# Scoring sixteen heads with two 64-row matmuls, and an attention tail in another order

## The chip, the cores and the metric

One core of one Trainium2 chip runs the whole program. The metric is the device time of one execution in microseconds, the median of several runs.

## What is computed

Four transformer layers work on x (4 x 512 tokens of 128 features). Each adds a gated cross-attention over a context of 77 tokens and then a gated feed-forward block:

```python
x = x + tanh(g_xattn[l]) * xattn_l(layernorm(x), ctx)
x = x + tanh(g_ffn[l]) * ffn_l(layernorm(x))

# attention of the first layer: 16 heads of 8 features
q = split_heads(query @ Wq + bq); k = ...; v = ...
attn = softmax(q k^T / sqrt(8)); ctx = attn v; return ctx @ Wo + bo

# feed-forward of the first layer (the second: silu, F = 352, a sigmoid gate on the routed input)
shared = (gelu(x @ w1s) * (x @ w2s)) @ w3s
idx = argmax(x @ Wg)            # one of 8 experts for each token
final = the same with W1[idx], W2[idx], W3[idx]
return shared + final
```

The third layer has 16 heads of 64 features and a dense block, the fourth 8 heads and 16 experts, two for each token. All is in 32-bit floats. Text here counts layers from 1; the code counts `l` from 0.

## The kernel before

The program is written engine by engine: every engine has its own list of instructions, and semaphores order them. A layer is cut into phases (keys, attention, shared part 0, routed, shared part 1, ...); most end with a barrier of all engines, but the attention of layers 1 and 2 runs into the shared phase without one.

*Attention.* The 2048 tokens are 16 tiles of 128. A tile's 16 heads are two units of 8 heads, 8 x 77 = 616 score columns. The keys are laid out so that one product gives all heads of a unit: `keys` holds for each head a copy of K^T (features in the partitions) that is zero outside that head's 8 partitions. So `score` multiplies `qT` (128 x 128, the stationary operand) by 2 x 308 columns for each unit and leaves them in two PSUM banks; units 0 and 1 have banks 0-1 and 2-3. VectorE (`shift`) takes the row maximum and subtracts it, ScalarE (`exps`) exponentiates, TensorE transposes the 616 columns in five pieces (`transpose_probs`), ScalarE copies them out (`probs_copy`), TensorE multiplies by the values (`attend`), VectorE divides by the sums (`scale_out`), TensorE transposes (`out_transpose`), ScalarE copies (`out_copy`), TensorE projects (`project`), VectorE updates x and takes its statistics (`new_x`, `tile_stats`), and GpSimd makes the reciprocal standard deviation (`tile_rstd`). The order of these steps for tile t, t+1 and t+2 within one iteration is written out by hand for each engine; each engine runs its list strictly in order. TensorE's list for one iteration: transposes of (t, 0), normalised x of t+2, `attend` (t-1, 1), queries of t+2, `score` (t+1, 1), transposes of (t, 1), `out_transpose` t-1, `attend` (t, 0), `project` t-1, `score` (t+2, 0). From tile 4 on two more steps ride along: the second layer norm of tile t-4 is transposed (line 751) and its 8 router logits are computed (line 705). In layer 1 GpSimd also folds a butterfly in 18 half stages between its own steps.

*The tail.* When tile 15 is through, the logits of tiles 12 to 15 are still to be made. `routes_tail` (TensorE) and `routes` (VectorE) do that and turn the logits into positions: maximum, one-hot rows (`hots_ready`), prefix sums on TensorE (`rank_psum`), positions (`pos_ready`). Then GpSimd scatters the 16 tiles (line 2073). Meanwhile the shared expert's block runs over token groups of 512: `up(g, c)` (lines 929, 930: two products of 512 columns for each 128 hidden features), ScalarE's activation (line 1267), VectorE's product `gate_hid` (line 1786), `down` (line 944). `up` number j waits for `gate_hid` number j-2, since they share PSUM banks. Layer 1 has four chunks c for each group, layer 2 three. In layer 2 ScalarE also scales the rows before they are scattered (`gate_rows`).

Of the kernel before, what the change touches and what calls it, by code (L numbers as in the profile page):

```python
# [90 lines left out]
def flamingo_kernel(nc, d, out):  # L91
# [5 lines left out]
    with ctx:  # L97
# [23 lines left out]
        heads16 = sb("heads16", 8)  # L121
        row_head = sb("row_head", NC * HG)
# [70 lines left out]
        def bank(n, a=0, b=BANK, parts=P):  # L193
# [20 lines left out]
            "combined", "down_moved", "router_in", "nmr_ready", "xn2_ready", "rT_psum", "rT_sbuf", "gated")}  # L214
# [411 lines left out]
        def _(pe):  # L626
# [80 lines left out]
            def attention_phase(l, z):  # L707
# [16 lines left out]
                def score(t, h, k, kt, first_two):  # L724
# [15 lines left out]
                    last.then_inc(s["scores_psum"], 1)  # L740

# [69 lines left out]
                if l == 3:  # L811
                    normalised(2, 0)
                    score(0, 0, 0, 0, True)
                    score(1, 0, 1, 1, True)
                else:
                    score(0, 0, 0, 0, True)
                    score(0, 1, 1, 0, True)
                    score(1, 0, 0, 1, False)

                def body(i):  # L820
                    for k in range(2):
                        t = 2 * i + k
                        start = isinstance(t, int) and t == 0
                        if l == 3:
# [19 lines left out]
                            if exists(t - 2, TILES):  # L844
                                project(t - 2)
                        else:
# [36 lines left out]
                else:  # L883
                    attend(last, 1, 1, False)
                    if l != 2:
# [63 lines left out]
            def shared_phase(kind, part, l, z):  # L949
# [4 lines left out]
                for g in groups:  # L954
                    for c in range(len(chunks(FFN[l]["F"]))):
                        if not (kind == "shared" and part == 0 and g == 0 and c < 3):
                            up(g, c)
# [4 lines left out]
            def routes_tail(l, z, up):  # L962
# [7 lines left out]
                if l == 0:  # L970
                    pe.wait_ge(s["loaded_rest"], 16 * len(rest_loads))
                else:
                    pe.wait_ge(s["experts_loaded"], 16 * len(next_experts[0]))
                pe.wait_ge(s["scores_shifted"], z["scores_shifted"])
                up(0, 0)
# [7 lines left out]
                up(0, 1)  # L983
                up(0, 2)
# [61 lines left out]
            for no, (kind, l, sub) in enumerate(phases):  # L1046
# [3 lines left out]
                elif kind == "attention":  # L1050
                    attention_phase(l, z)
# [11 lines left out]
        def _(act):  # L1063
# [7 lines left out]
            def keys_phase(l, z):  # L1071
# [30 lines left out]
                n, sel = (8, heads16) if l == 3 else (16, heads8)  # L1102
# [13 lines left out]
            def attention_phase(l, z):  # L1116
# [62 lines left out]
                def body(i):  # L1179
                    for k in range(2):  # L1180
                        t = 2 * i + k
                        if l == 3:
# [5 lines left out]
                            if exists(t + 3, TILES):  # L1188
                                normalised(t + 3, 1 - k)
                        else:  # L1190
# [54 lines left out]
            def shared_phase(kind, part, l, z, no):  # L1245
# [4 lines left out]
                if tail:  # L1250
                    act.wait_ge(s["rT_psum"], z["rT_psum"] + 1)
                    run(xnT_of[l][:, (TILES - 4) * P:(TILES - 1) * P], bank(5, P, 4 * P), ACT.Copy).then_inc(s["rT_sbuf"], 1)
                    second_norm(l, TILES - 1, at[no - 1])
                    act.wait_ge(s["rT_psum"], z["rT_psum"] + 2)
                    run(xnT_of[l][:, (TILES - 1) * P:TILES * P], bank(5, P, 2 * P), ACT.Copy).then_inc(s["rT_sbuf"], 1)
                for g in groups:
                    for c, (c0, cn) in enumerate(cs):
# [3 lines left out]
                        if tail and l == 1 and j >= 2 and 4 * (j - 2) < TILES:  # L1261
                            if j == 2:
                                gate(l)
                            for t in range(4 * (j - 2), 4 * (j - 1)):
# [3 lines left out]
                            .then_inc(s["hid_ready" if kind == "dense" else "act_ready"], 1)  # L1268
                        if kind == "shared" and part == 1 and l == 0:
# [58 lines left out]
        def _(dve):  # L1328
# [72 lines left out]
            def keys_phase(l, z, before):  # L1401
# [30 lines left out]
                if l == 0:  # L1432
                    dve.wait_ge(s["outs_in"], 16 * len(out_loads))
# [22 lines left out]
                n, sel = (8, heads16) if l == 3 else (16, heads8)  # L1456
# [27 lines left out]
            def attention_phase(l, z):  # L1484
# [88 lines left out]
                def body(i):  # L1573
                    for k in range(2):
                        t = 2 * i + k
                        early = isinstance(t, int)
                        if l == 3:
# [8 lines left out]
                            if exists(t + 3, TILES):  # L1586
                                normalised(t + 3, 1 - k, False)
                        else:
# [120 lines left out]
            def routes(l, z, gate_hid):  # L1709
# [26 lines left out]
                gate_hid(0)  # L1736
# [3 lines left out]
                gate_hid(1)  # L1740
# [19 lines left out]
            def shared_phase(kind, part, l, z):  # L1760
# [29 lines left out]
                if tail:  # L1790
                    routes(l, z, lambda c: gate_hid(0, c))
# [345 lines left out]
```

## Time and profile before

| | us |
|---|---|
| median of 3 runs | 924.07 (922.67 to 929.5) |
| the profiled execution: its time | 930.35 |
| the profiled execution: its span | 928.5 |
| TensorE / VectorE / ScalarE / GpSimd busy in it | 752 / 533 / 448 / 425 |
| mean granted TensorE clock | 0.91 |

A 32-bit matmul of the program is two instructions (two loads of weights, two matmuls) in the trace, a transpose is one. Matmuls are pipelined: the time that one takes from the stream is the distance from its start to the next one's start, not its own duration. The profiled execution took 1.9 us more than its span.

### The profile page before, as it was taken

What the parts mean: (1) busy time and instruction counts of PE and PEld (TensorE: products, weight loads), DVE (VectorE), ACT (ScalarE), POOL (GpSimd) and SP (SyncE); (2) the same over time, 40 slices, a digit from 0 to 9 for tenths busy, and PEclk for the clock granted to TensorE, in tenths of its full rate; (3) what the DMA queues carried; (4) which work ended last, traced back from release to release, by engine and by line L of the source; (5) the groups of instructions that cost most, each with busy time, mean ns of one, the idle gap of its engine ahead of it and who ended that gap; (6) DMA issues with size and microseconds to landing.
All of it is one profiled execution on the core that took longest, in us unless ns stands there. A gap on an engine that the chain in (4) does not pass through costs nothing. (4 is left out here: it accounts for less than half of the span.)

```text
span 928.5 us, 16365 instructions
## 1 busy us (share of the span) xinstructions
PE 751.7 (81%) x4974; PEld 623.1 (67%) x4975; DVE 533.4 (57%) x1466; ACT 448.3 (48%) x1434; POOL 424.8 (46%) x603
## 2 busy tenths in 40 slices
PE   5799998799973999987998969999695998409940
PEld 4588884599952888855887747777374787308940
DVE  5477653356554899953443657776334476673524
ACT  4566652133341566662343359999332676104520
POOL 2576763379674456416001525555341022075255
PEclk9999998999996999999899979999797799658975
DMA  9951207134260000021111130000501000015632
GB/s 284 262 164 47 67 3 241 43 129 136 62 151 13 1 1 1 1 92 52 49 54 40 55 104 1 1 2 1 165 3 30 1 1 2 0 51 175 171 111 82
DMA packets 91958, 66.18 MB, mean 71 GB/s; under 512 B 21220, under 2 KB 82822, under 8 KB 91894
## 3 DMA queue, kind: packets, MB, share of 16 engines
q1 hardware_dynamic: 82500, 45.64, 17.8%
q0 software_dynamic: 6992, 18.63, 6.2%
q10 hardware_dynamic: 2402, 1.12, 0.4%
q8 instruction: 33, 0.54, 0.2%
q14 instruction: 31, 0.25, 0.1%
HBM read 46.02 MB, written 16.81 MB: 68 GB/s over the span
## 5 line engine op out<-in xcount | busy, mean ns | idle before, releaser
L1150 ACT ACTIVATE probsT<-psum 128x640 f32<-128x640 f32 x112 | 88.8, 792 | 64.5 <-PE psum L753 64.3
L739 PE MATMUL psum<-keys,qT 128*128 128x308 f32 x320 | 102.9, 448 | 3.8 <-DVE probs L1522 2.0
L1959 POOL DMA_INDIRECT xn_all<-sorted_out,pos x48 | 48.7, 1014 | 103.8 <-DMA sorted_out<-y_out 70.1
L1805 DVE TENSOR_TENSOR hid<-hid,psum 128x256 f32<-128x256 f32 (+1 forms) x88 | 42.2, 502 | 88.5 <-ACT hid L1287 88.5
L2073 POOL DMA_INDIRECT sorted_in<-xn_all,pos x64 | 62.4, 974 | 59.3 <-DVE pos L1681 19.8
L1016 PE MATMUL psum<-xnT,region_r 128*128 128x128 f32 (+1 forms) x672 | 87.6, 285 | 0.7 <-DVE region_r L1812 0.5
L1016 PEld LDWEIGHTS psum<-xnT,region_r 128*128 128x128 f32 (+1 forms) x672 | 82.9, 197 | 1.7 <-issue 0.9
L1287 ACT ACTIVATE hid<-psum 128x256 f32<-128x256 f32 (+1 forms) x88 | 37.0, 448 | 82.1 <-PE psum L1016 82.1
L1144 ACT ACTIVATE probs<-psum,row_max 128x77 f32<-128x77 f32 x256 | 72.9, 478 | 4.3 <-DVE row_max L1509 4.3
L739 PEld LDWEIGHTS psum<-keys,qT 128*128 128x128 f32 x320 | 58.5, 202 | 19.1 <-issue 6.2
L1520 DVE TENSOR_REDUCE row_max<-psum 128x8 f32<-128x616 f32 x64 | 51.1, 799 | 24.8 <-PE psum L739 21.9
L779 PE MATMUL psum<-region_a,probsT 128*128 128x72 f32 (+1 forms) x480 | 62.9, 279 | 0.6 <-DVE x L1370 0.6
L779 PEld LDWEIGHTS psum<-region_a,probsT 128*128 128x128 f32 x480 | 59.0, 194 | 1.2 <-DVE x L1370 1.1
L1966 POOL COPY mean_var<-tile_mv 128x1 f32<-128x1 f32 x48 | 9.3, 193 | 96.5 <-DVE tile_mv L1366 96.5
L1967 POOL TENSOR_SCALAR tile_var<-tile_mv 128x1 f32<-128x1 f32 x80 | 17.8, 222 | 77.7 <-DVE tile_mv L1366 77.3
L753 PE MATMUL psum<-ident,probs 128*128 128x128 f32 x320 | 48.6, 285 | 2.9 <-POOL probs L2045 2.0
L753 PEld LDWEIGHTS psum<-ident,probs 128*128 128x128 f32 x320 | 38.5, 146 | 17.0 <-POOL probs L2045 9.6
L1969 POOL TENSOR_TENSOR rstd<-tile_var,minus_half 128x1 f32<-128x1 f32 x80 | 45.8, 572 | 6.7
L2021 POOL TENSOR_TENSOR region_a<-region_c,region_a 128x1232 f32<-128x1232 f32 x16 | 41.3, 2584 | 10.3 <-DVE psum L1517 8.7
L1509 DVE TENSOR_REDUCE row_max<-psum 128x8 f32<-128x616 f32 x48 | 38.4, 799 | 12.2 <-PE psum L739 11.1
L739 PE MATMUL psum<-keys,xnT 128*128 128x308 f32 x128 | 42.2, 457 | 3.1 <-ACT probs L1144 2.7
L1144 ACT ACTIVATE region_c<-psum,row_max 128x77 f32<-128x77 f32 x128 | 43.9, 619 | 0.0
(292 smaller groups left out, 1933.3 us busy)
## 6 DMA issues: line engine op xcount, KB each, us to landing
region_b<-in_L_ffn_up_weights POOLq DMA_DIRECT2D x9, 512.0 KB, 4.1
keys<-in_L_ffn_down_weights POOLq DMA_DIRECT2D x9, 512.0 KB, 4.1
region_a<-in_L_ffn_W SPq DMA_DIRECT2D x2, 2048.0 KB
sorted_in<-y_out SPq DMA_DIRECT2D x2, 2048.0 KB, 13.8
region_c<-sorted_in SPq DMA_DIRECT2D x16, 256.0 KB, 2.8
sorted_out<-region_c SPq DMA_DIRECT2D x16, 256.0 KB, 2.4
xin<-sorted_in SPq DMA_DIRECT2D x48, 64.0 KB, 1.8
sorted_out<-y_out SPq DMA_DIRECT2D x48, 64.0 KB, 1.6
```

The costliest lines, as they stand in the source:

```text
L739: last = mm(o, q[:, :], keys[:, at_k:at_k + UW // 2], start=True, stop=True)
L753: last = tr(psum[:, TRANSPOSED + i * P:TRANSPOSED + (i + 1) * P], P_SLOTS[l][k][:, c:c + P], ident[:, :])
L779: last = mm(bank(OUT, h * w, (h + 1) * w), pT, values[l][:, ds(b * (units * NC * w) + (h * NC + i) * w, w)], start=i == 0, stop=i == NC - 1)
L1016: last = mm(bank(2 * w + k, (i * C + c) * P, (i * C + c + 1) * P, parts=cn), up_now[k][:, (2 * i + w) * F + c0:(2 * i + w) * F + c0 + cn], ...
L1144: last = run(P_SLOTS[l][k][:, i * SK:(i + 1) * SK], bank(2 * (k % 2) + i // 4, (i % 4) * SK, (i % 4 + 1) * SK), ACT.Exp, bias=row_max[k][: ...
L1150: last = run(probsT[k][:, :], psum[:, TRANSPOSED:TRANSPOSED + TW], ACT.Copy)
L1520: nc.vector.reduce_max(row_max[p][:, :].rearrange("p (a h) -> p a h", a=2), src, AX.X).then_inc(s["row_max_done"], 1)
L1805: last = tt(hid[k][0:parts, a:b], hid[k][0:parts, a:b], bank(2 + k, a, b, parts=parts), ALU.mult)
L1959: pool.indirect_dma_start((keys if c else xn_all)[:, t * D:(t + 1) * D], None, sorted_out[l][c], bass.IndirectOffsetOnAxis(ap=pos[c][:, t: ...
L1969: tt(rstd[:, ds(t, 1)], tile_var[k][:, :], minus_half[:, 0:1], ALU.pow).then_inc(s["rstd_ready"], 1)
L2021: tt(bias1_masked[t % 2].rearrange("p (h k) -> p h k", k=SK), bias1[:, q * 2 * UW:(q + 1) * 2 * UW].rearrange("p (h k) -> p h k", k=SK), m ...
L2073: pool.indirect_dma_start(sorted_in[c], bass.IndirectOffsetOnAxis(ap=pos[c][:, t:t + 1], axis=0), xn_all[:, t * D:(t + 1) * D], None).then ...
```

## The change

In layer 1 the keys of head i (partitions 8i to 8i+7) and of head i+8 (64 partitions further) share the same 77 columns: `half_heads` is the sum of the two masks, and `keys` has 8 x 77 columns for each batch row instead of 16 x 77. A unit's scores are then a product over 64 partitions, 0 to 63 for unit 0 and 64 to 127 for unit 1; the four products of a tile are issued together, unit 0 and unit 1 in turn, once both units of the tile before have been shifted. The order of TensorE's, ScalarE's and VectorE's lists of layer 1 follows. In the tail of layers 1 and 2 the first `up` comes ahead of the last output transpose, the layer-norm rows of tiles 13 and 14 ahead of the last `out_copy`, `up(0, 1)` ahead of the last four tiles' logits, the first two `gate_hid` ahead of `routes` instead of within it, and in layer 1 `up(0, 3)` ahead of the prefix sums too.

```diff
+        half_heads = sb("half_heads", HG)
...
+            def first_shared_up(l, no):
...
+                shared_steps("shared", 0, l, z)[0](0, 0)
...
+                def scores_of_both(t):
+
+                    pe.wait_ge(s["qT_sbuf"], z["qT_sbuf"] + t + 1)
+                    if t:
+                        pe.wait_ge(s["scores_shifted"], z["scores_shifted"] + 2 * t)
+                    at_k = t // QT * UW
+                    for half in range(2):
+                        for h in range(2):
+                            rows_h = slice(64 * h, 64 * h + 64)
+                            last = mm(bank(2 * h + half, 0, UW // 2), qT[t % 2][rows_h, :],
+                                      keys[rows_h, at_k + half * (UW // 2):at_k + (half + 1) * (UW // 2)], start=True, stop=True)
+                            if half:
+                                last.then_inc(s["scores_psum"], 1)
...
+                        elif l == 0:
+                            transpose_probs(t, 0, 2 * k, start)
+                            if exists(t - 2, TILES):
+                                project(t - 2)
+                            if exists(t + 1, TILES):
+                                scores_of_both(t + 1)
+                            if exists(t + 2, TILES):
+                                if exists(t - 2, TILES):
+                                    new_x_read(t - 2)
+                                normalised(t + 2, k)
+                            if exists(t - 1, TILES):
+                                attend(t - 1, 1, 1, False)
+                            if exists(t + 2, TILES):
+                                queries(t + 2, k)
+                            transpose_probs(t, 1, 2 * k + 1, False)
+                            attend(t, 0, 0, start)
...
+                                out_transpose(t - 1, 1 - k)
...
+                    if l == 0:
+                        project(last - 1)
                     attend(last, 1, 1, False)
+                    if l in STREAMED:
+                        first_shared_up(l, no + 1)
...
-                up(0, 0)
+                up(0, 1)
                 pe.wait_ge(s["rT_sbuf"], z["rT_sbuf"] + 1)
...
-                up(0, 1)
-                up(0, 2)
+                for c in range(2, len(chunks(FFN[l]["F"]))):
+                    up(0, c)
```

ScalarE and VectorE:

```diff
+                        elif l == 0:
+                            probs_copy(t, 0, 0)
+                            if exists(t + 2, TILES):
+                                normalised(t + 2, k)
+                                queries(t + 2, k)
+                            if exists(t + 1, TILES):
+                                exps(t + 1, 0, 2 - 2 * k)
+                            probs_copy(t, 1, 1)
...
+                            if exists(t - 1, TILES):
+                                out_copy(t - 1)
+                            if exists(t + 1, TILES):
+                                exps(t + 1, 1, 3 - 2 * k)
...
-                if l != 2:
-                    out_copy(TILES - 1)
                 if l in STREAMED:
                     second_norm(l, TILES - 3, z)
                     second_norm(l, TILES - 2, z)
+                if l != 2:
+                    out_copy(TILES - 1)
...
+                        if tail and j == 0:
+                            act.wait_ge(s["rT_psum"], z["rT_psum"] + 1)
...
+                        if tail and j == 1:
+                            second_norm(l, TILES - 1, at[no - 1])
...
+                    dve.wait_ge(s["keys_in"], 16 * len(key_loads))
+                    tt(half_heads[:, :], heads8[:, 0:HG], heads8[:, HG:2 * HG], ALU.add).then_inc(s["half_heads_set"], 1)
+                    dve.wait_ge(s["half_heads_set"], 1)
...
+                        elif l == 0:
+                            if exists(t - 2, TILES):
+                                new_x(t - 2, k)
+                            if exists(t + 1, TILES):
+                                shift(t + 1, 0, 2 - 2 * k, early and t == 0)
+                            if exists(t - 1, TILES):
+                                scale_out(t - 1, 1 - k)
+                            if exists(t + 1, TILES):
+                                shift(t + 1, 1, 3 - 2 * k, early and t == 0)
...
-                gate_hid(1)
+                gate_hid(2)
...
+                    gate_hid(0, 0)
+                    gate_hid(0, 1)
                     routes(l, z, lambda c: gate_hid(0, c))
```

In layer 2's tail ScalarE's `gate` and the four batches of `gate_rows` now stand ahead of activations 3 to 6 instead of 2 to 5.

## Rows read from the trace of the kernel before

**Rows 1.** Windows by stage; after the span: busy us (x count) of each engine

```profile
core 0: us, PE busy (x) PEld busy (x) DVE busy (x) ACT busy (x) POOL busy (x), PEclk, DMA share, GB/s
58.50:124.00 65.50, 65.50 (x471) 58.10 (x469) 45.63 (x119) 41.90 (x100) 46.90 (x82) 1.00 0.15 50
...
135.00:149.50 14.50, 11.61 (x34) 5.36 (x34) 6.82 (x27) 5.78 (x11) 2.03 (x6) 0.88 0.55 188
149.50:180.10 30.60, 26.60 (x128) 17.36 (x128) 9.81 (x18) 4.97 (x9) 15.51 (x16) 0.94 0.39 110
```

**Rows 2.** Timeline (start us, duration us) of TensorE, one tile of layer 1

```profile
74.02 1.20 PE L739 MATMUL psum<-keys,qT 128*128 128x308 f32 x4
75.06 0.71 PE L753 MATMUL psum<-ident,probs 128*128 128x128 f32 x5
...
75.86 1.31 PE L779 MATMUL psum<-region_b,probsT 128*128 128x72 f32 x10
77.01 0.43 PE L793 MATMUL psum<-wo,outT 128*128 128x128 f32 x2
77.28 1.20 PE L739 MATMUL psum<-keys,qT 128*128 128x308 f32 x4
...
80.59 1.20 PE L739 MATMUL psum<-keys,qT 128*128 128x308 f32 x4
```

**Rows 3.** Timeline of TensorE in layer 3's keys phase

```profile
514.94 8.46 PE L674 MATMUL psum<-ctxT,region_a 128*128 128x308 f32 x32
...
526.24 0.44 PE L687 MATMUL psum<-brow,ones_row 1*77 1x128 f32 x2
526.61 2.61 PE L688 MATMUL psum<-region_a,region_c 64*77 64x128 f32 x32
...
539.48 1.31 PE L700 MATMUL psum<-region_c,region_a 64*128 64x308 f32 x8 [1.33 <-DVE keys L1425]
```

**Rows 4.** Timeline of VectorE over the same tile as rows 2

```profile
77.48 0.35 DVE L1370 SCALAR_TENSOR_TENSOR x<-psum,tanh_g,x 128x128 f32<-128x128 f32 x1 [0.59 <-PE psum L793]
...
78.52 0.80 DVE L1520 TENSOR_REDUCE row_max<-psum 128x8 f32<-128x616 f32 x1
...
79.36 0.80 DVE L1522 TENSOR_TENSOR probs<-psum,row_max 128x616 f32<-128x616 f32 x1
...
80.36 0.26 DVE L1547 RECIPROCAL out_inv<-psum 128x16 f32<-128x16 f32 x1 [0.20 <-PE psum L779]
...
80.65 0.29 DVE L1551 TENSOR_TENSOR out_n<-psum,out_inv 128x128 f32<-128x128 f32 x1
```

**Rows 5.** Timeline, first tiles: one VectorE key block, TensorE's first transposes of tiles 0 to 2

```profile
16.12 1.43 DVE L1460 TENSOR_TENSOR keys<-kT,heads 128x1232 f32<-128x1232 f32 x1
...
34.49 0.71 PE L753 MATMUL psum<-ident,probs 128*128 128x128 f32 x5
...
40.39 0.71 PE L753 MATMUL psum<-ident,region_c 128*128 128x128 f32 x5
...
46.47 0.71 PE L753 MATMUL psum<-ident,probs 128*128 128x128 f32 x5
```

**Rows 6.** Timeline, layer 1's tail: last scores, projection 14, logits, ranks, gate

```profile
126.05 1.25 PE L739 MATMUL psum<-keys,qT 128*128 128x308 f32 x4
...
133.50 0.43 PE L793 MATMUL psum<-wo,outT 128*128 128x128 f32 x2
...
142.47 0.19 DVE L1729 COPY region_r<-psum 128x32 f32<-128x32 f32 x1 [4.60 <-PE psum L705]
...
147.28 0.29 DVE L1744 TENSOR_TENSOR region_r<-psum,rc_step 128x128 f32<-128x128 f32 x1 [1.16 <-PE psum L989]
...
151.33 2.08 PE L929 MATMUL psum<-region_c,region_a 128*128 128x512 f32 x2 [2.27 <-DVE keys L1786]
```

**Rows 7.** Timeline of GpSimd in layer 2's tail: first and last of 16 scatters

```profile
418.14 1.12 POOL L2073 DMA_INDIRECT sorted_in<-xn_all,pos  x1 [9.60 <-ACT xn_all L1235]
...
437.24 0.96 POOL L2073 DMA_INDIRECT sorted_in<-xn_all,pos  x1 [0.30 <-issue]
```

More of the change, by code:

```diff
@@ L955, in shared_phase @@
                     for c in range(len(chunks(FFN[l]["F"]))):
-                        if not (kind == "shared" and part == 0 and g == 0 and c < 3):
+                        if not (kind == "shared" and part == 0 and g == 0):
                             up(g, c)
@@ L1189, in body @@
                                 normalised(t + 3, 1 - k)
+                        elif l == 0:
+                            probs_copy(t, 0, 0)
+                            if exists(t + 2, TILES):
+                                normalised(t + 2, k)
[3 more added lines that the diff above has]
+                            probs_copy(t, 1, 1)
+                            if exists(t + 3, TILES):
+                                layer_norm(t + 3, 1 - k)
+                            if exists(t - 3, TILES):
+                                second_norm(l, t - 3, z)
+                            if exists(t - 1, TILES):
+                                out_copy(t - 1)
+                            if exists(t + 1, TILES):
+                                exps(t + 1, 1, 3 - 2 * k)
                         else:
@@ L1249, in shared_phase @@
                 tail = kind == "shared" and part == 0
[L1250 to L1255, printed above, removed]
                 for g in groups:
@@ L1260, in shared_phase @@
                         h = ((n % 2) * C + c) * 512
-                        if tail and l == 1 and j >= 2 and 4 * (j - 2) < TILES:
-                            if j == 2:
+                        if tail and l == 1 and 3 <= j < 7:
+                            if j == 3:
                                 gate(l)
-                            for t in range(4 * (j - 2), 4 * (j - 1)):
+                            for t in range(4 * (j - 3), 4 * (j - 2)):
                                 gate_rows(t)
@@ L1268, in shared_phase @@
                             .then_inc(s["hid_ready" if kind == "dense" else "act_ready"], 1)
+                        if tail and j == 0:
+                            act.wait_ge(s["rT_psum"], z["rT_psum"] + 1)
+                            run(xnT_of[l][:, (TILES - 4) * P:(TILES - 1) * P], bank(5, P, 4 * P), ACT.Copy).then_inc(s["rT_sbuf"], 1)
+                        if tail and j == 1:
+                            second_norm(l, TILES - 1, at[no - 1])
+                            act.wait_ge(s["rT_psum"], z["rT_psum"] + 2)
+                            run(xnT_of[l][:, (TILES - 1) * P:TILES * P], bank(5, P, 2 * P), ACT.Copy).then_inc(s["rT_sbuf"], 1)
                         if kind == "shared" and part == 1 and l == 0:
@@ L1793, in shared_phase @@
                     for c in range(C):
-                        if kind != "dense" and not (tail and g == 0 and c < 2):
+                        if kind != "dense" and not (tail and g == 0 and c < 3):
                             gate_hid(g, c)
```

28 lines of the change are left out of this document (17 added, 11 removed).

## The prediction

> **What bounds the kernel now.** I read the windows by stage first, then the timeline of one tile, engine by engine. In the steady part of layer 1's attention TensorE is busy 65.50 of 65.50 us, VectorE 45.63, ScalarE 41.90 and GpSimd 46.90 [rows 1]. That "busy" is pipelined durations, so it needs the timeline: one tile lasts 80.59 - 74.02 = 6.57 us, and the groups of TensorE's list follow one another with no gap [rows 2]. TensorE is the bound there, VectorE has work for 45.63/65.50 x 6.57 = 4.6 us a tile, ScalarE 4.2, GpSimd 4.7. The scores of one unit take 75.06 - 74.02 = 1.04 us of the stream for 4 instructions, 0.26 each, so 2.08 us of the 6.57 [rows 2]. In the shared phase behind it TensorE is the bound as well (26.60 of 30.60 us, the 16 scatters 15.51) [rows 1]. So work taken from TensorE in these stages is time, until another engine or a wait comes next.
>
> **Part 1: scores over 64 partitions.** The same product exists in the kernel before, in layer 3's keys phase: line 700 multiplies 64 x 128 by 64 x 308, with partitions 0-63 and 64-127 in turn and a bank for each. Eight instructions take 1.31 us with the last one's own duration; the full-height product next to it has 32 in 8.46 [rows 3]. A 308-column matmul lasts about 0.42 from start to end (line 674: 8.46 - 31 x 0.26 = 0.40), so the distance is (1.31 - 0.42)/7 = 0.127 us against 0.26. Two half-height products do run side by side in this kernel. A tile's scores are then 8 x 0.127 = 1.02 us instead of 2.08.
>
> What it adds is a change of array height twice a tile. The trace has such changes only between 1 and 64 partitions: line 687's two instructions start at 526.24, its second one at 526.24 + 0.44 - 0.27 = 526.41, and line 688 starts at 526.61, 0.20 later where 0.11 is the normal distance for 128 columns [rows 3]. I take 0.09 for each change, 0.18 a tile. The bounds are 0 and 0.30 each (a load of weights and the end of the running matmul in full). TensorE's own sum: 6.57 - 2.08 + 1.02 + 0.18 = 5.69 us.
>
> By the Trainium skill (TensorEngine Tiling, Key Properties) a change of tiling mode drains the TensorE. If a change cost a whole drain, as an estimate the 0.42 us of a 308-column matmul less its 0.26, it would be 0.16 each and the sum 0.14 more a tile; the row shows less, but for another pair of heights.
>
> **Part 2: the loop between TensorE and VectorE.** All four score banks now belong to one tile, and the new order puts `attend` (t, 0) right behind things that VectorE must give it. I follow one tile from the start P of a `project`. The scores start at P + 0.27 + 0.09 = P + 0.36 (77.28 - 77.01 [rows 2]). VectorE's `new_x` starts at P + 0.47 and ends 1.04 later, at P + 1.51 (77.48 to 78.52 [rows 2, 4]); unit 0's scores are there at P + 0.36 + 5 x 0.127 + 0.42 = P + 1.41, just before. `shift` takes 1.64 (78.52 to 79.36 + 0.80), `scale_out` 0.58 (80.36 to 80.65 + 0.29) [rows 4]: with 0.03 between them P + 3.76. TensorE in the meantime has scores, a transpose, `attend` 1.15, queries 0.27 and five transposes and is free at about P + 3.55, so it waits 0.25 for `out_scaled`, a wait it did not have. Then two logit instructions, `attend` 1.15 (77.01 - 75.86), the output transpose and six transposes at 0.10 each (eight such instructions took 75.86 - 75.06 = 0.80) [rows 2]: the next P is at 3.80 + 1.15 + 0.90 = 5.85 us. The queue behind that wait is all of TensorE's list; VectorE goes on with unit 1's `shift` meanwhile. ScalarE's 4.2 us and GpSimd's 4.7 fit into 5.85, and the butterfly's double half stages have two tiles of slack. So a streamed tile goes from 6.57 to 5.85, 0.72 saved, 10 tiles (4 to 13): **7.2 us**, between 3.7 (6.2 us: changes at 0.30) and 10.7 (5.5 us: changes at 0, wait hidden).
>
> **Part 3: start and end of the attention.** Tiles 2 and 3 have no logits; they go from 6.08 (46.47 - 40.39 [rows 5]) to 5.4-5.5: **1.2 us**. Tiles 0 and 1 took 46.47 - 34.49 = 11.98 [rows 5]; followed through the new order with the durations above, 4.4 + 5.5 = 9.9: **2.0**. VectorE's key blocks have half the columns, so the first is 0.7 shorter; it stands ahead of the copies that TensorE's value products wait for, and the added sum of the masks takes back some 0.15: **0.55** (0 to 0.7). ScalarE's eight dropped key copies end long before anything needs them: nothing. The last two tiles had no next scores to make already before: from the last scores to `project` 14 there were 7.45 us [rows 6]; in the new order the last scores are those of both units, and behind them stand two tiles' `attend`s with two waits for `scale_out`: 9.55. Against a steady tile's saving that gives back **1.4** (0 to 2).
>
> **Part 4: layer 1's tail.** Measured from `project` 14 (133.50 [rows 6]). Before, VectorE gets the last logits at +8.97, the ranks at +13.78, and TensorE goes on with group 1 at +17.83, with 8 `up`s left. After: `attend` 15, then `up(0, 0)` (four instructions of 512 columns, 4 x 0.26 x 512/308 = 1.72 us) ahead of the last output transpose, which is 0.9 later than it could be; in return `up(0, 0)` no longer stands between `second_norm` 15 and its transpose. ScalarE has the activation and its load of tables there, ahead of the copy of the router rows: logits at +8.35. `gate_hid` 0 is out of the chain (by its 512 columns some 0.66, where 616 take 0.80 [rows 4]) and the ranks no longer stand behind an `up` that waits for `gate_hid`: +12.15. One `up` more is done when `routes` ends. Together 1.63 (13.78 - 12.15) + 1.72 (the `up`) = **3.35** (1 to 5). The granted clock was 0.88 in this stage and 0.94 in the next [rows 1]; I take no gain from it.
>
> **Part 5: layer 2's tail.** The same edits, but here the phase ends with GpSimd: 16 scatters from 418.14 to 437.24 + 0.96 [rows 7]. They start with the positions. `up(0, 0)` and the activation ahead of the router rows make the logits about 1.2 later, the gates taken out of the chain give 1.7 back: **0.6** (-1 to +2). The gated rows are scaled in batches of four, and GpSimd needs one batch in 4 x (437.24 - 418.14)/15 = 5.1 us; I take them as ready in time, also one activation later. Layer 2's attention itself is not touched.
>
> **Sum.** 0.55 + 2.0 + 1.2 + 7.2 - 1.4 + 3.35 + 0.6 = 13.5 us. The profiled execution took 930.35 (span 928.5), which would become 916.9. Its time is 6.3 above the median; on the median 924.07 - 13.5 = **910.6**.
>
> **Rivals.** (a) *The loop takes it.* VectorE's 4.6 us of work a tile now lies partly in series with the scores, since no unit can be scored while the other is shifted. If the waits between the engines are 0.4-0.5 us longer than my sum, a tile takes 6.3 and the ten tiles give 2.7; with less at the ends and tails the whole is 4 to 8 us: about 918. For it: three chains of nearly equal length (5.69, 5.85, ScalarE's close behind). Against: the distances are from rows and contain their semaphores. The Trainium skill (TensorEngine Tiling, PSUM Bottleneck) says that tiling speeds up TensorE but not the emptying of PSUM; by the rows VectorE's sum is under mine.
>
> (b) *Slower: the half-height products do not run side by side when their weights are two halves of one `qT`, and each change of height costs a whole matmul, 0.42.* Then a tile is 4.49 + 2.08 + 0.84 = 7.4 us, +0.84 over 14 tiles = 12 slower, less 4 of the tails: about 932. It decides from the point where a tile's scores with their changes cost more than 2.08 + 4/14 = 2.4 us, since the tails give 4 us. Against it stand line 700's rows, which have the same shapes [rows 3].
>
> (c) *The tails lose.* The later output transpose and the table load ahead of the router rows cost 2 us in each layer and only the scores gain: about 915 to 917.
>
> (d) *Better:* changes of height are free and the wait for `out_scaled` is hidden: 5.5 a tile and 5 us from layer 1's tail: about 904.
>
> **How the numbers follow.** Forecast 0.50, (a) 0.20, (b) 0.05, (c) 0.10, (d) 0.15. The forecast's own range is 907 to 914. The range 903 to 920 takes in (c), (d) and most of (a), and leaves out (b) and the worst of (a). One per cent is 9.2 us, about what a measurement of this kernel can tell from no change: faster by more than that is below 914.8, which the forecast, (d) and a small part of (c) give: 0.73; within it 0.22; slower 0.05.
>
> **What would show it.** In the profile after: line 739's scores of layer 1 as 64*128 64x308, 8 of them in about 1.02 us of stream plus 0.3; tiles 5.85 apart and TensorE idle 0.25 before `attend` (t, 0), put down to VectorE's out_n; layer 1's attention ending about 10 us earlier; ranks 12 us behind `project` 14; layer 2's first scatter half a microsecond earlier relative to its own `project` 14. I am wrong if the 8 instructions take near 2 us, if the tiles stand above 6.2, or if what layer 1 gains is lost in a later stage (a phase that waits for a load whose time is fixed, or TensorE's clock at its 1.2 GHz level in a stage where it was at 2.4).

## The result and the profile after

Median 920.23 us against 924.53 in the same runs; ratio 0.9946, 95% interval 0.9927 to 0.9965. The forecast was 910.6. The gain is 4.3 us (5.0 by the ratio) instead of 13.5. The profiled span is 924.3 us, 4.2 less than before, so the two profiles can account for the difference. By stretch, before and after: start to the first scores 29.07 and 28.30; first scores to `project` 14 of layer 1 104.43 and 104.68; from there to the first scores of layer 2 160.76 and 157.30; to its `project` 14 108.61 and 109.90; to its first scatter 15.27 and 14.59; the rest 510.36 and 509.53. Layer 1's attention, where I expected 9 us, gave nothing from its first scores on. The tails gave the time that was forecast, but in layer 1 nearly half of it came by way of the clock, which I had left out.

The windows by stage, as in [rows 1]: TensorE is no longer busy all of the time in the steady part, and the granted clock of the tail is 1.00 where it was 0.88.

```profile
58.50:124.00 65.50, 62.45 (x486) 51.79 (x484) 44.71 (x124) 44.26 (x102) 46.90 (x82) 1.00 0.15 49
135.00:149.50 14.50, 11.03 (x39) 5.33 (x38) 9.27 (x31) 6.08 (x11) 2.78 (x6) 1.00 0.61 207
```

Timeline of one tile, TensorE (against [rows 2]), VectorE ([rows 4]) and ScalarE together:

```profile
71.73 0.39 PE L818 MATMUL psum<-wo,outT 128*128 128x128 f32 x2
72.05 1.31 PE L762 MATMUL psum<-keys,qT 64*128 64x308 f32 x8
72.16 0.35 DVE L1435 SCALAR_TENSOR_TENSOR x<-psum,tanh_g,x 128x128 f32<-128x128 f32 x1 [1.53 <-PE psum L818]
...
73.29 0.33 PE L724 MATMUL psum<-ident,xin 128*128 128x128 f32 x1
73.39 0.80 DVE L1588 TENSOR_REDUCE row_max<-psum 128x8 f32<-128x616 f32 x1 [0.33 <-PE psum L762]
...
75.00 0.37 ACT L1176 ACTIVATE qT<-psum,cols 128x128 f32<-128x128 f32 x1 [1.06 <-PE psum L730]
...
75.22 0.29 DVE L1619 TENSOR_TENSOR out_n<-psum,out_inv 128x128 f32<-128x128 f32 x1
75.26 0.71 ACT L1184 ACTIVATE region_c<-region_c 128x616 f32<-128x616 f32 x1
...
75.66 0.36 PE L706 MATMUL psum<-router_w,region_c 128*128 128x8 f32 x2 [0.15 <-DVE out_n L1619]
75.87 0.69 ACT L1198 ACTIVATE probsT<-psum 128x640 f32<-128x640 f32 x1
75.87 1.31 PE L804 MATMUL psum<-region_b,probsT 128*128 128x72 f32 x10
...
76.45 0.49 ACT L1210 ACTIVATE xin<-x,minus_mean,rstd 128x128 f32<-128x128 f32 x1
...
76.84 0.48 ACT L1286 ACTIVATE xn_all<-x,minus_mean,rstd 128x128 f32<-128x128 f32 x1
77.02 0.27 PE L811 MATMUL psum<-ident,out_n 128*128 128x128 f32 x1
...
77.47 0.30 PE L776 MATMUL psum<-ident,xn_all 128*128 128x128 f32 x1 [0.17 <-ACT xn_all L1286]
...
78.15 0.39 PE L818 MATMUL psum<-wo,outT 128*128 128x128 f32 x2
...
78.47 0.53 PE L762 MATMUL psum<-keys,qT 64*128 64x308 f32 x2
```

The tile lasts 78.47 - 72.05 = 6.42 us (6.57 before, 5.85 forecast). The scores themselves are as forecast: 8 in (1.31 - 0.42)/7 = 0.127 us each. Read TensorE's gaps against the next row: L811 starts at 77.02 and needs 0.11, but L776 comes at 77.47. It waits for `xn_all`, the second norm, and that is the last of five ScalarE steps in a row (75.00 to 77.32) which only began when the queries came from TensorE. This is a loop through ScalarE that my sum did not have.

The start (against [rows 5]), timeline of TensorE. The scores at 28.30 take 2.43 for 8 where they take 1.31 later; the granted clock is 0.50, which is the 1.2 GHz level, up to 37.7 us, and behind the first scores TensorE stands idle 2.97 us:

```profile
28.30 2.43 PE L762 MATMUL psum<-keys,qT 64*128 64x308 f32 x8 [0.46 <-ACT qT L1176]
33.69 1.33 PE L778 MATMUL psum<-ident,probs 128*128 128x128 f32 x5 [2.97 <-ACT probs L1184]
34.95 2.42 PE L762 MATMUL psum<-keys,qT 64*128 64x308 f32 x8
...
46.05 0.71 PE L778 MATMUL psum<-ident,probs 128*128 128x128 f32 x5
```

End of the attention and tail (against [rows 6]), timeline of TensorE and VectorE:

```profile
123.01 1.31 PE L762 MATMUL psum<-keys,qT 64*128 64x308 f32 x8
...
132.98 0.49 PE L818 MATMUL psum<-wo,outT 128*128 128x128 f32 x2 [0.37 <-ACT outT L1205]
...
149.20 1.12 PE L982 MATMUL psum<-region_c,region_a 128*128 128x512 f32 x2 [2.27 <-DVE keys L1862]
```

```profile
141.50 0.19 DVE L1806 COPY region_r<-psum 128x32 f32<-128x32 f32 x1 [0.83 <-PE psum L706]
145.16 0.29 DVE L1820 TENSOR_TENSOR region_r<-psum,rc_step 128x128 f32<-128x128 f32 x1 [0.53 <-PE psum L1037]
```

Layer 2's scatters (against [rows 7]) start at 414.77 and end at 433.88 + 0.95.

### The profile page after: what moved, and what is told of

It reads as the page before. It is cut to its first block and busy times, and to the rows that moved or that the text cites. A ratio compares the mean times of both kernels' runs of the same rounds, so it can differ in the third digit from the quotient of the medians.

```text
span 924.3 us, 16342 instructions
## 1 busy us (share of the span) xinstructions
PE 742.0 (80%) x4974; PEld 610.8 (66%) x4975; DVE 529.6 (57%) x1467; ACT 446.8 (48%) x1426; POOL 423.6 (46%) x603
## 5 line engine op out<-in xcount | busy, mean ns | idle before, releaser
L750 PE MATMUL psum<-keys,qT 128*128 128x308 f32 x192 | 62.7, 455 | 2.4 <-DVE probs L1590 1.1
L778 PEld LDWEIGHTS psum<-ident,probs 128*128 128x128 f32 x320 | 37.7, 145 | 18.0 <-POOL probs L2123 9.6
L1435 DVE SCALAR_TENSOR_TENSOR x<-psum,tanh_g,x 128x128 f32<-128x128 f32 x64 | 22.2, 347 | 39.2 <-PE psum L818 30.8
```

Source lines behind the costliest of these rows:

```text
L750: last = mm(o, q[:, :], keys[:, at_k:at_k + UW // 2], start=True, stop=True)
L778: last = tr(psum[:, TRANSPOSED + i * P:TRANSPOSED + (i + 1) * P], P_SLOTS[l][k][:, c:c + P], ident[:, :])
```

## Experiments

"Stretch A" is the time from layer 1's first scores to its `project` 14, free of the start, which scatters: the first scores come at 25.0 to 29.1 us in the 16 profiles.

| kernel | ratio to before (95%) | streamed tile | stretch A |
|---|---|---|---|
| before | 1 | 6.57 | 104.43 |
| the change | 0.9946 (0.9927 to 0.9965) | 6.42 | 104.68 |
| tails_only | 0.9977 (0.9951 to 1.0003) | 6.57 | 104.92 |
| scores_only | 0.9961 (0.9939 to 0.9984) | 6.42 | 104.70 |
| act_order | 0.9902 (0.9869 to 0.9935) | 6.06 | 103.63 |
| warm | 0.9901 (0.9871 to 0.9931) | 6.42 | 104.63 |
| combo | 0.9851 (0.9806 to 0.9896) | 6.06 | 99.44 |
| combo_old_tails | 0.9917 (0.9886 to 0.9947) | 6.06 | 99.61 |
| up_later | 1.0003 (0.9971 to 1.0034) | 6.42 | 105.95 |
| order_only | 1.0059 (1.0032 to 1.0086) | 7.10 | 112.66 |
| unpaired | one run | 6.42 | 104.74 |
| same_rows | one run | 7.45 | 122.78 |
| warm2 | 1.0030 (1.0007 to 1.0053) | 6.42 | 104.53 |
| combo_warm2 | 0.9953 (0.9928 to 0.9978) | 6.06 | 99.63 |
| hold | 0.9919 (0.9890 to 0.9948) | 6.42 | 107.47 |
| combo_hold | 0.9847 (0.9814 to 0.9880) | 6.06 | 99.38 |

Within stretch A the part from the first `project` to `project` 14 hardly depends on the clock at the start, and the same program repeats there within 0.05 us: 88.34 in before and in tails_only, 86.38 to 86.43 in the seven kernels with the change's attention and its lists, 82.49 to 82.54 in the five with ScalarE's new list, 94.77 in order_only, 99.27 in same_rows.

**tails_only.** Edit: the branches `elif l == 0` of the attention taken out, 16-head keys again.

> The kernel before with the reordered tails alone; layer 1's attention and its 16-head keys as before. My reading of the two traces: of the 4.2 us that the change gained, the tails brought 3.3 us (layer 1) + 0.7 us (layer 2), and the half-height scores 0.5 us, less 1.1 us at the start of layer 2's attention, where TensorE's granted clock was at half for 6.8 us instead of 3.4. So this kernel should be 4 us faster than before (ratio 0.9955 to 0.997), ranks 12.2 us behind project 14 and tiles of layer 1 still 6.57 us apart. Rival: the scores did bring several us and a later stage took them; then this kernel gains under 2 us (ratio 0.998 or more).

**scores_only.** Edit: the tails of the kernel before, the rest as changed.

> The half-height scores and the new order of layer 1's attention with its halved keys, but the tails of both layers as before. Same reading: layer 1's attention ends 0.5 us earlier than before and the total is the same within 1 us (ratio 0.998 to 1.001), tiles 6.4 us apart. Rival: the scores gain several us on their own and only their combination with the tails hides it; then 4 us or more faster (ratio below 0.996).

2.1 us (-0.3 to 4.5) and 3.6 us (1.5 to 5.7): taken alone, the medians say neither that the tails brought nearly all nor the reverse; their product, 0.9938, is near the change's 0.9946. The traces of both are sharper. tails_only has its first scatter 15.32 us behind `project` 14 (15.37 with the whole change, 16.98 before, 16.80 in scores_only). From the first scatter to the last `new_x` it was 28.91 us before and 27.22 after, but 27.29 in scores_only, which still has the old tail. The windows behind the first scatter say why:

```profile
146.98:176.98 30.00, 24.99 (x128) 16.71 (x128) 9.71 (x16) 4.78 (x8) 16.11 (x17) 1.00 0.36 97
```

```profile
144.16:174.16 30.00, 24.08 (x130) 16.60 (x131) 9.67 (x15) 4.61 (x9) 16.10 (x17) 1.00 0.44 132
```

The first row is scores_only, the second act_order below: both had the full clock there, where before had 0.94 and the change 0.93. Old tail against new at full clock is 27.29 to 25.57, 1.72; at 0.94 it is 28.91 to 27.22, 1.69. So the additional `up` is worth 1.7 us, and the clock in this stage another 1.6 that one profile has and another has not. Why scores_only's median gained 3.6 us with no gain in stretch A stays open; the interval reaches down to 1.5.

The way to the first scatter has a clock of its own too. Windows from `project` 14 to the first scatter of layer 1, for before, combo_old_tails (below; also the old tail) and the change:

```profile
133.50:150.48 16.98, 13.11 (x48) 6.72 (x47) 8.51 (x35) 5.97 (x11) 2.35 (x8) 0.90 0.54 183
126.77:142.22 15.45, 11.58 (x46) 6.23 (x46) 8.52 (x35) 5.97 (x11) 2.48 (x9) 1.00 0.54 184
132.98:148.35 15.37, 12.75 (x50) 6.82 (x50) 9.35 (x36) 6.57 (x12) 2.48 (x9) 1.00 0.50 167
```

At the full clock the old tail takes 15.45 and the new one 15.37: the edits by themselves bring 0.08 there. In before the clock was at half for 3.4 us of this stretch. Over both layers the old tail has such a dip in four of its six passages (16.80 to 16.98 us instead of 15.27 and 15.45), the new tail in none of 24, and the tail of up_later in both of its two. So the new tail keeps the clock up, and that, not the shorter chain, is its 1.6 us in layer 1.

**act_order.** ScalarE's list alone:

```diff
                             probs_copy(t, 0, 0)
+                            if exists(t - 3, TILES):
+                                second_norm(l, t - 3, z)
                             if exists(t + 2, TILES):
                                 normalised(t + 2, k)
+                            if exists(t + 3, TILES):
+                                layer_norm(t + 3, 1 - k)
+                            if exists(t + 2, TILES):
                                 queries(t + 2, k)
...
-                            if exists(t + 3, TILES):
-                                layer_norm(t + 3, 1 - k)
-                            if exists(t - 3, TILES):
-                                second_norm(l, t - 3, z)
```

> The changed kernel with only ScalarE's list of layer 1's attention reordered: second_norm(t-3) stands right behind the copy of the probabilities of unit 0, layer_norm(t+3) ahead of the copy of the queries; same instructions. Theory: the loop of 6.41 us a tile runs through ScalarE, since TensorE's transposes of the next unit 0 wait for second_norm(t-3), which is at the end of ScalarE's list. From the rows of the tile at S = 72.05 (logits at S + 3.61, then 0.21 + 1.15 of attend, output transpose 0.11, queue 0.11, five transposes and the project 0.55 + 0.32) the tile falls to about 6.06 us; ten tiles make 3.5 us, ratio to before 0.990 to 0.992. Rival 1: VectorE and TensorE alone make the 6.4 us; then tiles stay at 6.4 and the time at that of the changed kernel (0.9946). Rival 2: the earlier second_norm makes ScalarE wait for GpSimd's statistics and delays the copy of the normalised tile; then tiles above 6.5 and slower.

Timeline of one tile:

```profile
70.36 1.31 PE L762 MATMUL psum<-keys,qT 64*128 64x308 f32 x8
...
71.11 0.50 ACT L1287 ACTIVATE xn_all<-x,minus_mean,rstd 128x128 f32<-128x128 f32 x1
...
73.97 0.36 PE L706 MATMUL psum<-router_w,region_c 128*128 128x8 f32 x2 [0.15 <-DVE out_n L1620]
...
75.34 0.27 PE L811 MATMUL psum<-ident,out_n 128*128 128x128 f32 x1
75.45 0.27 PE L776 MATMUL psum<-ident,xn_all 128*128 128x128 f32 x1
...
76.42 0.53 PE L762 MATMUL psum<-keys,qT 64*128 64x308 f32 x2
```

The second norm is ready 3.8 us ahead of L776, which follows L811 by 0.11; the tile is 6.06 us, the number expected, and from the first `project` to `project` 14 it is 3.85 us less than in the change (3.5 expected). Both rivals fall by the tiles. The ratio is 0.0044 lower, 4 us, with intervals that overlap a little. What is left of TensorE's waits is the 0.15 for out_n. Stretch A fell by only 1.05, though: up to the first `project` it was 2.8 longer, and here the clock was at half until 41.9 us, 16.7 behind the first scores.

**warm.** `for _ in range(28): tr(bank(OUT, 256, 256 + P), ident, ident)` behind `scores_of_both(0)`; its results are used by nobody.

> The changed kernel with 28 more transposes of the identity on TensorE behind the first scores of layer 1, into a bank that nobody reads yet; they fill the 3 us in which TensorE stood idle. Theory: tiles 0 to 2 took 12.36 us instead of 9.9 because TensorE's granted clock was at half up to about 37 us (scores 2.43 us for 8 instructions instead of 1.31); with no idle time there the clock rises earlier and the time falls by 1 to 2.5 us (ratio to before 0.992 to 0.9935). Rival: the clock rises at the same time whatever TensorE does there, or the added work itself delays the first transposes; then the same time as the changed kernel or up to 2 us slower.

The clock was at full 5.6 us behind the first scores (9.4 in the change), but the 28 transposes ended 1.65 too late, and stretch A is the same. The ratio is lower by 0.0045, with intervals that overlap a little; in the trace the difference lies in layer 2's attention (106.58 us to `project` 14 instead of 109.90), where nothing was edited. Hence 16 of them:

**combo.** act_order's list and 16 transposes.

> ScalarE's new order of the run before, and in addition 16 transposes of the identity behind the first scores (28 of them ended 1.65 us after the first probabilities were ready; 16 x 0.17 = 2.7 us fit into the 3.0 us in which TensorE was idle). Theory: tiles stay at 6.06 us, and the granted clock is at full from tile 0 on, where it rose only at 41.9 us in the run with ScalarE's order alone: time between the first scores and tile 2's transposes 16 us instead of 20.5 in that profile; the whole 1 to 2.5 us less than with ScalarE's order alone (915 us, ratio to before 0.987 to 0.990). Rival: the late rise was one profile's accident and not the median's, then the same 917 us (0.990 to 0.992).

Stretch A 99.44, that is 5.24 less than with the change: 3.84 from the first `project` to `project` 14 and 1.40 at the start, where the clock was at full after 5.6 us. Over the 16 profiles: with full-height scores the clock is at full 2.6 to 5.2 us behind the first scores (three kernels), with half-height ones and no transposes 8.6 to 16.7 (eight), with the transposes 5.5 to 6.1 (five). (In before and combo_warm2 the profile has no record of the clock ahead of its rise and shows 1.00 there; the durations show the lower level: the 8 scores at 29.07 in before take 3.64 where order_only's take 2.24 at the full clock.) Combo is the fastest version up to here, 15.6 us under its own runs of before: 1.0 to 1.9%. Its interval overlaps act_order's, so what the 16 transposes add is shown by the traces and not by the medians.

**combo_old_tails.** Combo with the tails of before.

> ScalarE's new order and the 16 transposes at the start, with the half-height scores, but the tails of the kernel before. Beside the run with all of them it prices the tails once more, from the side where the attention is at its best. Theory: the tails are worth 3.3 + 0.7 = 4 us by the traces, so this kernel has a ratio 0.004 higher than the one with all (0.988 to 0.991 against 0.9851). Rival: the tails are worth the 2 us that the kernel with them alone measured (0.9977), then 0.987.

0.0066 above combo, 6 us with an interval of about 5: it agrees with 4, and doesn't exclude 2. The traces give 0.07 + 1.72 us in layer 1 and 2.26 in layer 2, whose tail had the clock's dip here.

**unpaired.** The two loops of `scores_of_both` exchanged: `for h in range(2): for half in range(2):`.

> The changed kernel, but all 4 score instructions of unit 0 (partitions 0 to 63) first and then the 4 of unit 1, so that half-height products stand behind one another on the same partitions. Theory: only the alternation makes them run side by side; the pitch within a unit goes back to 0.26, the 8 take 1.04 us more of the stream, and with TensorE's idle 0.3 a tile filled up the tile goes from 6.41 to about 7.0 to 7.2 us. Rival: half the height alone makes an instruction shorter; then pitch 0.13 and tiles of 6.4.

```profile
75.17 0.39 PE L818 MATMUL psum<-wo,outT 128*128 128x128 f32 x2
...
75.49 1.31 PE L762 MATMUL psum<-keys,qT 64*128 64x308 f32 x8
...
76.73 0.33 PE L724 MATMUL psum<-ident,xin 128*128 128x128 f32 x1
...
76.83 0.80 DVE L1588 TENSOR_REDUCE row_max<-psum 128x8 f32<-128x616 f32 x1 [0.33 <-PE psum L762]
```

My theory fell: pitch, tile and VectorE's start are the same. But unit 0's four were issued first here and VectorE still waited until 1.34 behind the first; so they did not end at 3 x 0.127 + 0.42 = 0.80. That left two readings (half the height makes an instruction shorter, or the two halves run side by side), and the next run tells them apart.

**same_rows.** `rows_h = slice(0, 64)` for both units, so that unit 1's scores are unit 0's once more and those of its own eight heads are left out.

> The changed kernel, but unit 1's scores are also made from partitions 0 to 63 (so they are unit 0's scores again, and the output changes). All 8 half-height products of a tile stand on the same 64 partitions. It tells apart why the pitch was 0.127 us whether the two units' instructions alternated or not. Theory A (two products run side by side on the two halves of the array, in either order of issue): with one half only they queue, the 8 take about 2.1 us, VectorE's first reduction starts about as before and the tile goes from 6.41 to 7.0 to 7.3 us. Theory B (a product over 64 partitions takes half the time by itself): pitch 0.13, scores 1.31 us, tile 6.41 us.

```profile
78.02 2.34 PE L762 MATMUL psum<-keys,qT 64*128 64x308 f32 x8
...
79.87 0.80 DVE L1588 TENSOR_REDUCE row_max<-psum 128x8 f32<-128x616 f32 x1 [0.85 <-PE psum L762]
```

Theory A: on one half of the partitions the pitch is (2.34 - 0.42)/7 = 0.27 us. Half the height saves nothing by itself; two halves at the same time do, in either order of issue. The tile came out at 7.45, above my 7.0 to 7.3, since VectorE starts 0.5 later too.

The single instructions say how. Windows over the scores' line alone, from 0.02 us behind the first start, in unpaired and in same_rows:

```profile
75.51:75.52 0.01, 0.01 (x2) 0.01 (x2) 1.00 0.99 410
78.04:78.05 0.01, 0.01 (x1) 0.01 (x1) 1.00 0.00 0
```

Two matmuls are already running in unpaired, one in same_rows. In unpaired the eight start in pairs, at 0, 0.36, 0.62 and 0.88 us with 0.01 between the two of a pair, and the instructions that report each unit as done are the two of the last pair: unit 1's were taken up beside unit 0's, though issued behind them. In same_rows the starts are 0, 0.36, 0.62, 0.88, 1.14, and so on. So each half keeps the pace of a full-height product, 0.26 us, and 0.127 is the mean of two streams. The last pair ends at 0.88 + 0.42 = 1.30, and VectorE starts at 1.34.

**order_only.** The new order and tails, but `q[:, :]`, 16-head keys and both units over 128 partitions.

> The changed kernel's order and tails with the keys and scores of the kernel before: 16 heads' keys, scores over all 128 partitions, both units back to back. It prices the order alone. Theory: TensorE has the same work as before, but its waits (out_n, second_norm) are added to it, tiles 6.9 to 7.1 us instead of 6.57; layer 1's attention is 4 to 8 us longer than before, the tails give 3 to 4 back: ratio to before 1.000 to 1.005. So of the half-height scores' 1.04 us a tile, about half is spent on the order. Rival: the order is free, tiles 6.6 us and the ratio that of the tails alone (0.9955 to 0.998).

```profile
77.14 0.30 PE L775 MATMUL psum<-ident,xn_all 128*128 128x128 f32 x1 [0.38 <-ACT xn_all L1285]
...
77.83 0.39 PE L817 MATMUL psum<-wo,outT 128*128 128x128 f32 x2
...
78.05 2.24 PE L761 MATMUL psum<-keys,qT 128*128 128x308 f32 x8
```

This is where the gain went. The order alone makes the tile 7.10 us and stretch A 112.66, 7.7 longer than in tails_only; the half-height scores take 8.0 off again, to 104.68. From the first `project` to `project` 14, clear of the start, it is 6.4 and 8.4. The order is needed for the scores to be together, and it cost most of what they gave.

**up_later.** `first_shared_up(l, no + 1)` moved behind `project(last)`.

> The changed kernel with the shared part's first up step moved from ahead of the last output transpose to behind the last project, in layers 1 and 2. Theory: the last new_x, second_norm and the routes come 0.5 to 1 us earlier in both layers; in layer 1 TensorE's work and so the time stay the same, in layer 2, whose phase ends with the scatters, the time falls by 0.5 to 0.9 us: in all 0.5 to 1 us less than the changed kernel (ratio to before 0.9935 to 0.994). Rival: ScalarE's activation with its load of tables now stands later ahead of the router rows and takes all of it back; then ranks no earlier than 12.2 us behind project 14 and the time is the same.

```profile
133.25 1.23 PE L804 MATMUL psum<-region_b,probsT 128*128 128x72 f32 x10
135.25 0.30 PE L811 MATMUL psum<-ident,out_n 128*128 128x128 f32 x1 [0.77 <-DVE out_n L1619]
136.42 0.80 PE L818 MATMUL psum<-wo,outT 128*128 128x128 f32 x2 [0.86 <-ACT outT L1205]
137.01 1.92 PE L982 MATMUL psum<-region_c,region_a 128*128 128x512 f32 x2
...
139.94 0.49 PE L1021 MATMUL psum<-ident,xn_all 128*128 128x128 f32 x3
```

Both theories were wrong by sign. The output transpose does come 0.8 earlier, but its copy waits behind a second norm, TensorE is idle 0.77 and 0.86, and the `up` then stands in the chain ahead of L1021, partly at the lower clock (1.92 and 1.39 for what takes 1.07 and 1.02). The first scatter is 18.27 us behind `project` 14 instead of 15.37, and 17.71 instead of 14.59 in layer 2. Where the change has the `up`, it fills waits and the clock stays at full.

**warm2, combo_warm2, hold, combo_hold.** 110 transposes of the identity: at the start of layer 2's attention in the first two, at the end of its keys in the others.

> The changed kernel with 110 transposes of the identity at the start of layer 2's attention, in the 13.9 us in which TensorE stands idle there. Theory: my 1.1 us of loss at this place is the granted clock, at half when the first scores come (8 in 4.0 us instead of 2.24) and again behind them; with TensorE busy the clock stays at full, the time from the first scores to layer 2's project 14 falls from 109.9 us (106.6 in the other runs) to about 104, and the median by 1.5 to 4 us (ratio to before 0.990 to 0.993). Rival: the clock falls all the same, or the first scores are not on the critical path, then 0.9946 as the changed kernel.

> ScalarE's new order, the 16 transposes at the start and the 110 ahead of layer 2's attention, with the new tails: the best of each. Theory: attention of layer 1 at 99.4 us from first scores to project 14, layer 2's at about 104; ratio 0.981 to 0.984, 910 us or less. Rival: what the clock gives at layer 2's start it loses later; then 0.985 as without the 110.

> The changed kernel with the same 110 transposes, but at the end of layer 2's keys, ahead of the end of the phase, at which TensorE stood idle for 13.3 us; there they take 12 us that nobody waits for, where at the start of the attention they began too late and stood in the path. Theory: the granted clock is at full at the first scores of layer 2's attention, from there to project 14 it takes 105.5 us (as in the run whose transposes came late) instead of 109.9, and the stretch ahead of the first scores is some 1 us shorter; the median falls by 1.5 to 4 us (ratio to before 0.990 to 0.993). Rival: this clock costs little in the median, since the other runs show 106.6 us in this stretch; then 0.994.

> The best version so far (ScalarE's new order, 16 transposes at the start) with the same 110 transposes at the end of layer 2's keys. Theory: layer 2's attention from first scores to project 14 in 105.5 us instead of 106.6 and the stretch ahead of it 1 us shorter: ratio 0.9825 to 0.984. Rival: 0.985 as without them, or worse if later stages get a lower clock for it.

```profile
283.10 14.47 PE L832 MATMUL psum<-ident 128*128 128x128 f32 x110 [13.30 <-POOLq L236]
```

Timeline of warm2: I had read the 13.9 us of idle time as open to TensorE's next phase, but 13.30 of them are the phase's end, which waits for GpSimd. The transposes began behind it and put all of 14.47 us in the path. From first scores to layer 2's `project` 14 it was 105.47 at full clock, against 106.6 in seven other runs and 109.90 in the change. In hold, TensorE:

```profile
268.97 12.17 PE L661 MATMUL psum<-ident 128*128 128x128 f32 x110
283.01 0.30 PE L726 MATMUL psum<-ident,xin 128*128 128x128 f32 x1 [1.87 <-ACT xin L1212]
...
286.62 4.38 PE L752 MATMUL psum<-keys,qT 128*128 128x308 f32 x8 [0.37 <-ACT qT L1180]
```

The transposes end at 281.14 and the clock is down again at the first scores (4.38 for 8 that take 2.34 in warm2): the mechanism I wanted was not made. In combo_hold it was made in part: TensorE stood idle only 0.70 us behind the transposes and the first scores took 2.34, but 8.4 us behind them the clock was at half again. The stretch took 106.58 in hold and 107.14 in combo_hold, and combo_hold's ratio is combo's: the rival holds. hold's own 0.9919 has an interval that overlaps the change's. Over the 16 profiles the stretch has 105.5 to 109.9 us, with the same program of this layer's attention; so the 1.3 us by which the change's profile is longer than before's are no part of the change that I can show.

## Why the prediction was wrong

**Part 1 was right in the scores, low in the changes of height.** 0.127 us each; from L818 to the scores 0.32 where order_only has 0.22, and 1.24 - 8 x 0.127 = 0.22 behind them: 0.10 and 0.22, 0.32 a tile instead of 0.18. The trace of before has other changes of height that I overlooked, from 96 to 128 partitions and back with no price at all (0.11, the normal distance), and the 0.32 can't be read from them either. The estimate that I made from the Trainium skill's drain (TensorEngine Tiling, Key Properties), 0.16 for each change, has the sum right, if not the two parts. Rival (b) is out.

**Part 2 failed at "ScalarE's 4.2 us and GpSimd's 4.7 fit into 5.85".** They fit as a sum, but not in their order: the second norm stood last in ScalarE's list, and TensorE's next transposes stand behind it. I followed the loop TensorE to VectorE only. The tile was 6.42 instead of 5.85, the ten tiles (58.23 to 122.04, against 58.60 to 124.32 before) gave 1.9 us instead of 7.2. act_order shows 0.36 of the 0.57 a tile to be this. In its rows the other 0.21 are: L706 3.61 behind the first score (forecast 3.44), since VectorE starts at 1.34 and not at 1.15 (I had unit 0's scores at 1.05, as one stream of 0.127 each, where they come with unit 1's at 1.30); 2.13 from there to the next `project` (2.05); less 0.04 from `project` to the scores. Of the changes of height the one into the scores lies in this loop; the one behind them is covered by the 0.15 us that TensorE waits for `out_n`.

**Part 3 failed at the start.** From the first scores to tile 2's transposes: 17.40 before, 17.75 after, where I took 2.0 off. I used durations at full clock for a stretch in which the new order leaves TensorE idle for 3 us with the clock at half. In combo, where the clock was at full 3.8 us earlier, it took 16.35: 1.4 of the missing 2.35 goes with the clock, and no run splits the other 0.95. That no clock was in the sum is the step that failed here; how late it rises differs between profiles (8.6 to 16.7 us with such scores), so the size is in part luck. Tiles 2 and 3 (46.05 to 58.23, 12.18; before 12.13) gave nothing instead of 1.2, by the loop of Part 2. The end cost 10.94 - 9.18 = 1.8, forecast 1.4. The 0.55 of the key blocks is smaller than the scatter of the start. Together 9.3 of stretch A's forecast 9.0 are missing: 2.35 + 1.25 + 5.3 + 0.35.

**Part 4 had the number right and half of the cause.** Behind `project` 14: logits 8.52 (8.35 forecast), ranks 12.18 (12.15), TensorE's next group 16.22; the last `new_x` came 3.29 earlier than before (3.35). Of its two terms, 1.72 for the additional `up` holds (1.7). The other, 1.63 for the shorter chain, was measured against a tail of before in which the clock was at half for 3.4 us. At the full clock the old tail (combo_old_tails) has its logits at 7.43 and its ranks at 12.25, so the chain is 0.07 shorter and the rest is the clock, from which I had said that I take no gain.

**Part 5 was right.** Layer 2's first scatter came 0.68 earlier (0.6), with the logits 1.1 later (1.2) as forecast; before's tail of layer 2 had the full clock. In the two other profiles with the old tail it had not, and there the difference is 2.3.

Rival (a) came nearest, "the loop takes it", at 918, with the engine wrong: its 6.3 a tile was for VectorE.

## What to carry to other kernels

When one engine's work in a loop is cut, follow each other engine's list in order, to its last step, and ask who waits for that step; a sum of busy times that fits says nothing. A reordering that makes the cut possible has a price of its own: run it alone. A stretch in which the changed kernel leaves TensorE idle is to be costed with rows taken at the clock that it will then have, and a row of the kernel before is to be checked for the clock that it had.

## What the hardware showed that I had not expected

Two products over 64 partitions each overlap even when four of one half are issued ahead of four of the other: 8 in 1.31 us either way, 2.34 when all are on one half. They start in pairs 0.01 us apart, each half at 0.26 us an instruction, so the halves' results come out together, at 1.30 us, in both orders. And where an `up` of 1.7 us stands in TensorE's list went with whether the clock fell to its 1.2 GHz level in the tail: in none of 24 passages with the change's place, in four of six with the old tail, in both with up_later's.
